# A graph network of four layers on one core: loop bodies of eight groups in the attention passes, and two biases of the edge network moved off TensorE

### What is the reference?

```python
# layer 3, twice (hops)
a_input = concat([ent[head], ent[tail]])            # per edge
e = leaky_relu(sum(a_input @ W * relation_emb[edge_type]), 0.2)
m = segment_max(e, head); ex = exp(e - m[head])
alpha = ex / segment_sum(ex, head)[head]
ent = l2_normalize(segment_sum(ent[tail] * alpha, head) + ent)
# layer 4
h = relu(concat([x[dst], edge_attr]) @ W1 + b1)     # 96 -> 64
m = relu(h @ W2 + b2)                               # 64 -> 64
x = segment_sum(m, dst) / max(count, 1) + x
```

### What does the change do?

In the attention passes TensorE and VectorE get loop bodies of eight groups, as an inner loop of two halves inside the old loop; the number of the message buffer, which goes round after sixteen groups, is computed in registers. GpSimd waits for the gathers itself and passes one count on, and the types are staged for four groups at a time. In the edge pass b1 is added to the node table once, b2 is added to every message on VectorE, into a buffer in SBUF that ScalarE and VectorE then read, and both three-row products go; `rest` and `low_part` come one step later. TensorE's loop there stays at sixteen groups.

```diff
+def schedule_halves(eng, n, lead, extra, step):
+
+    for t in range(16):
+        step(t, t % 8, t // 8, t // 8 % 2)
+    loops = (n - lead) // 16 - 1
+    with eng.Fori(0, loops, 1) as i:
+        with eng.Fori(0, 2, 1) as h:
+            for u in range(8):
+                step(i * 16 + h * 8 + (16 + u), u, i * 2 + h + 2, h)
+    for t in range(16 * (loops + 1), n + extra):
+        step(t, t % 8, t // 8, t // 8 % 2)
+
+
+def slot(t, k, u, h):
+
+    if static(t):
+        return (t + k) // 4 % 4
+    n = (u + k) // 4
+    return {-1: h * -2 + 3, 0: h * 2, 1: h * 2 + 1, 2: h * -2 + 2}[n]
...
-        wts = {n: sb(f"w_{n}", list(A[n].shape)) for n in ("w0a", "w0b", "w3a", "w3b", "w3c", "b3a", "b3c", "WT", "relT")}
-        bias = {n: sb(f"b_{n}", [P, D]) for n in ("b0a", "b0b")}
+        wts = {n: sb(f"w_{n}", list(A[n].shape)) for n in ("w0a", "w0b", "w3a", "w3b", "w3c", "WT", "relT")}
+        bias = {n: sb(f"b_{n}", [P, D]) for n in ("b0a", "b0b", "b3a", "b3c")}
...
-        relf_a = [lay.take(8 * C) for _ in range(2)]
+        relf_a = [lay.take(4 * C) for _ in range(2)]
+        MaV = work_sb[:, 0:16 * C * WA].rearrange("p (f g j w) -> p f g j w", f=4, g=4, j=C)
...
+                        pool.wait_ge(s_ag[u], d0 + 64 * (turn + 1))
+                        pool.sem_inc(q["mg"], 1)
                     schedule(pool, QG, 4, 0, 0, step)
-                    for f in range(4):
-                        pool.wait_ge(s_ag[f], d0 + 64 * (QG // 4))
...
-                        if u % 8 == 4 and there(t + 4, NG):
-                            act.wait_ge(q["sel"], C * (b0 + t - 4))
-                            types(turn * 2 + u // 8 + 1, (u // 8 + 1) % 2)
+                        if u % 4 == 2 and there(t + 6, NG):
+                            act.wait_ge(q["sel"], C * (b0 + t + 2))
+                            types(turn * 4 + (u + 6) // 4, (u + 6) // 4 % 2)
...
-                    def weighted_sum(t, u):
-                        m = Ma[(u % 16) // 4][:, (u % 4) * C * WA:(u % 4 + 1) * C * WA]
+                    def weighted_sum(t, u, f):
                         pe.wait_ge(q["sw"], b0 + t + 1)
                         if there(t - 2, NG):
                             pe.wait_ge(q["acc"], b0 + t - 1)
                         for j in range(C):
                             last = nc.tensor.matmul(ps[6 + u % 2][:, 0:D + 1], SW[u % 2][:, j * P:(j + 1) * P],
-                                                    m[:, j * WA:j * WA + D + 1], start=(j == 0), stop=(j == C - 1))
+                                                    MaV[:, bass.ds(f, 1), u % 4, j, 0:D + 1], start=(j == 0), stop=(j == C - 1))
...
-                    def step(t, u, turn):
+                    def step(t, u, turn, h):
                         if there(t - 2, NG):
-                            score_rows(t - 2, u + 14)
+                            score_rows(t - 2, u + 6)
                         if there(t - 4, NG):
-                            weighted_sum(t - 4, u + 12)
+                            weighted_sum(t - 4, u + 4, slot(t, -4, u, h))
                         if there(t - 3, NG):
-                            turn_weights(t - 3, u + 13)
+                            turn_weights(t - 3, u + 5)
                         if there(t, NG):
                             near_part(t, u, turn)
-                    schedule(pe, NG, 16, 0, 4, step)
+                    schedule_halves(pe, NG, 0, 4, step)
...
-                    def add_far(t, u, turn):
+                    def add_far(t, u, turn, f):
                         if u % 4 == 0:
-                            dve.wait_ge(s_ag[u // 4], d0 + 64 * (turn + 1))
+                            dve.wait_ge(q["mg"], i0 + turn * 2 + u // 4 + 1)
                         dve.wait_ge(q["sel"], C * (b0 + t + 1))
-                        m = Ma[u // 4][:, (u % 4) * C * WA:(u % 4 + 1) * C * WA]
                         nc.vector.scalar_tensor_tensor(
-                            out=x4[u % 2], in0=pe4[u % 2], scalar=-1.0,
-                            in1=m.rearrange("p (j w) -> p j w", w=WA)[:, :, WA - 1], op0=ALU.mult, op1=ALU.subtract
+                            out=x4[u % 2].unsqueeze(1), in0=pe4[u % 2].unsqueeze(1), scalar=-1.0,
+                            in1=MaV[:, bass.ds(f, 1), u % 4, :, WA - 1], op0=ALU.mult, op1=ALU.subtract
...
-                        u2, u3, u4 = (u + 2) % 16, (u + 3) % 16, (u + 4) % 16
+                    def step(t, u, turn, h):
+                        u2, u3, u4 = (u + 2) % 8, (u + 3) % 8, (u + 4) % 8
                         if there(t + 4, NG):
-                            select(t + 4, u4, turn + (u + 4) // 16)
+                            select(t + 4, u4, turn + (u + 4) // 8)
                         if there(t, NG):
                             add(t, u)
                         if there(t + 4, NG):
-                            add_far(t + 4, u4, turn + (u + 4) // 16)
+                            add_far(t + 4, u4, turn + (u + 4) // 8, slot(t, 4, u, h))
...
-                        step(t, t % 16, -1)
-                    schedule(dve, NG, 16, 4, 0, step)
+                        step(t, t % 8, -1, 1)
+                    schedule_halves(dve, NG, 4, 0, step)
...
+                    def with_bias(t, u):
+                        dve.wait_ge(q["m"], t + 1)
+                        if there(t - 2, NG):
+                            dve.wait_ge(q["rest"], t - 1)
+                        nc.vector.tensor_tensor(msg3[u % 2].rearrange("p (j w) -> p j w", w=D),
+                                                ps[4 + u % 2][:, 0:C * D].rearrange("p (j w) -> p j w", w=D),
+                                                bias["b3c"][:].unsqueeze(1).to_broadcast([P, C, D]), ALU.add
+                                                ).then_inc(q["pre"], 1)
+
                     def rest(t, u):
 
                         dve.wait_ge(q["hi"], t + 1)
@@ -1653,7 +1680,7 @@
                             dve.wait_ge(q["lo"], t - 1)
                         nc.vector.scalar_tensor_tensor(
                             out=left[u % 2].rearrange("p (j w) -> p j w", w=D),
-                            in0=ps[4 + u % 2][:, 0:C * D].rearrange("p (j w) -> p j w", w=D), scalar=0.0,
+                            in0=msg3[u % 2].rearrange("p (j w) -> p j w", w=D), scalar=0.0,
                             in1=ME[u % 4][:, :, 0:D], op0=ALU.max, op1=ALU.subtract).then_inc(q["rest"], 1)
...
-                            rest(t + 4, u + 4)
+                            with_bias(t + 4, u + 4)
+                        if there(t + 3, NG):
+                            rest(t + 3, u + 3)
                         if there(t, NG):
                             dve.wait_ge(q["out"], t + 1)
                             if there(t - 2, NG):
@@ -1680,8 +1709,8 @@
                                                     AX, ALU.add).then_inc(q["sum"], 1)
                         if there(t + 4, NG):
                             one_hots(t + 4, u + 4)
-                        if there(t + 3, NG):
-                            low_part(t + 3, u + 3)
+                        if there(t + 2, NG):
+                            low_part(t + 2, u + 2)
...
-                        act.wait_ge(q["m"], t + 1)
+                        act.wait_ge(q["pre"], t + 1)
                         if there(t - 4, NG):
                             act.wait_ge(q["out"], t - 3)
-                        nc.scalar.activation(ME[u % 4][:, :, 0:D], ps[4 + u % 2][:, 0:C * D].rearrange(
-                            "p (j w) -> p j w", w=D), ACT.Relu).then_inc(q["hi"], 1)
+                        nc.scalar.activation(ME[u % 4][:, :, 0:D], msg3[u % 2].rearrange("p (j w) -> p j w", w=D),
+                                             ACT.Relu).then_inc(q["hi"], 1)
...
-                        nc.tensor.matmul(ps[2 + u % 2][:, 0:2 * P], b1[:, 0:P], ones3[:], start=True, stop=False)
+                        e = OH_m[(u % 8) // 4][:, (u % 4) * C * P:(u % 4 + 1) * C * P].rearrange(
+                            "p (h s e) -> p s h e", h=2, s=2)
+                        for s in range(2):
+                            nc.tensor.matmul(ps[2 + u % 2][s * D:(s + 1) * D, 0:2 * P], own_u[u % 4][:, 0:D], e[:, s],
+                                             start=True, stop=False)
                         for h in range(2):
                             nc.tensor.matmul(ps[2 + u % 2][:, h * P:(h + 1) * P], wts["w3b"][:, h * P:(h + 1) * P],
                                              eaT[u % 4], start=False, stop=False)
-                        e = OH_m[(u % 8) // 4][:, (u % 4) * C * P:(u % 4 + 1) * C * P].rearrange(
-                            "p (h s e) -> p s h e", h=2, s=2)
                         for s in range(2):
-                            for j in range(3):
+                            for j in range(1, 3):
                                 last = nc.tensor.matmul(ps[2 + u % 2][s * D:(s + 1) * D, 0:2 * P],
```

(50 more changed lines are left out.)

### Where does the old version spend its time?

One profiled execution on the slowest core, in us unless ns is written; L12 is line 12 of the kernel. 1 busy time (PEld: TensorE's weight loads), 2 busy tenths in 40 slices (PEclk: granted clock), 3 DMA queues, 4 the chain that ended last, 5 costly groups with the idle time before them and its releaser, 6 DMA issues. The chain is left out here.

```text
span 17115.6 us, 361104 instructions
## 1 busy us (share of the span) xinstructions
PE 11759.2 (69%) x80912; PEld 9128.9 (53%) x80913; DVE 12224.2 (71%) x55073; ACT 6594.9 (39%) x16986; POOL 6134.4 (36%) x6549
## 2 busy tenths in 40 slices
PE   2677773266567547656655754888887888868998
PEld 2566663234544334433433433877777766756665
DVE  5766664367867876787787787778786777775666
ACT  0122220054046016205404600766665655644444
POOL 0577776603711730470271173233331233310000
PEclk9655555576578567657756755999998989978999
DMA  4011113576555557664554453843335633322222
GB/s 194 19 27 27 27 27 108 149 274 238 154 126 181 156 114 272 199 149 145 168 156 133 175 156 88 252 141 94 93 92 160 204 87 88 87 62 60 73 72 64
DMA packets 1294270, 2178.65 MB, mean 127 GB/s; under 512 B 169896, under 2 KB 945006, under 8 KB 1293550
## 3 DMA queue, kind: packets, MB, share of 16 engines
q1 hardware_dynamic: 999918, 1423.27, 24.8%
q0 software_dynamic: 293888, 751.22, 17.8%
HBM read 1193.72 MB, written 980.15 MB: 127 GB/s over the span
## 5 line engine op out<-in xcount | busy, mean ns | idle before, releaser
L1011 POOL DMA_INDIRECT work<-msg,gidx x2720 | 2624.2, 965 | 4511.9 <-ACT gidx L1000 3780.7
L1077 PE MATMUL ps<-work,za 128*128 128x192 bf16 x10880 | 1815.9, 343 | 1806.1 <-DVE za L1029 1091.3
L958 DVE TENSOR_SCALAR work<-ps,iota_p 128x512 bf16<-128x512 f32 x2720 | 1986.9, 749 | 1016.4 <-PE ps L905 988.2
L968 ACT CAST work<-ps 128x768 bf16<-128x768 f32 x2720 | 2111.4, 800 | 1072.4 <-PE ps L944 1031.6
L1077 PEld LDWEIGHTS ps<-work,za 128*128 128x128 bf16 x10880 | 1267.2, 130 | 2207.5 <-DVE za L1029 1216.8
L944 PE MATMUL ps<-za,work 128*128 x10880 | 1749.0, 297 | 624.8 <-DVE work L958 518.0
L1029 DVE TENSOR_SCALAR za<-iota,za 128x128 bf16<-128x128 bf16 x10880 | 2145.9, 286 | 33.3 <-ACT za L1003 33.3
L944 PEld LDWEIGHTS ps<-za,work 128*128 128x128 bf16 x10880 | 1089.7, 115 | 1511.7 <-issue 1383.6
L1332 POOL DMA_INDIRECT work<-msg,gidx x1088 | 1028.2, 945 | 2207.7 <-ACT gidx L1342 1940.3
L568 POOL DMA_INDIRECT rec_a<-work x1568 | 1557.7, 993 | 506.9 <-issue 476.5
L1448 DVE SCALAR_TENSOR_TENSOR work<-work,ps 128x96 f32<-128x96 f32 x4352 | 1110.6, 311 | 640.3 <-issue 355.8
(11 more groups left out here) (285 smaller groups left out, 23341.9 us busy)
## 6 DMA issues: line engine op xcount, KB each, us to landing
msg<-work SPq DMA_DIRECT2D x1360, 384.0 KB, 2.4
work<-oh_kept_b SPq DMA_DIRECT2D x408, 512.0 KB, 4.3
msg<-work SPq DMA_DIRECT2D x544, 264.0 KB, 3.5
za<-oh_kept_a SPq DMA_DIRECT2D x272, 512.0 KB, 3.9
oh_kept_a<-work SPq DMA_DIRECT2D x272, 256.0 KB, 2.5
oh_kept_b<-work SPq DMA_DIRECT2D x272, 256.0 KB, 2.5
work<-msg,gidx POOLq DMA_INDIRECT x3808
rec_a<-nodes SPq DMA_DIRECT2D x68, 576.0 KB, 16.4
```

The source lines that it names most:

```text
L958: nc.vector.tensor_scalar(oht(u), row_bank[u % 4], iota_p[:], None, ALU.is_equal).then_inc(q["oht"], 1)
L968: nc.scalar.copy(EV[u // 2][:, (u % 2) * C * W3:(u % 2 + 1) * C * W3].rearrange("p (h w) -> p h w", h=2), ps2[1 + u % 2][:].rearrange("p ( ...
L1011: pool.indirect_dma_start(M[u][:, k * C * W3:(k + 1) * C * W3], None, msg3[:, :], bass.IndirectOffsetOnAxis(gidx[u][:, k:k + 1], 0)).then_ ...
L1077: last = nc.tensor.matmul(ps[4 + u % 4][:, 0:W3], S[u % 4][:, j * P:(j + 1) * P], m[:, j * W3:(j + 1) * W3], start=(j == 0), stop=(j == C ...
```

### How fast was the old version?

| what | value |
|---|---|
| time, median of 3 runs | 17117.7 us (17109.35 to 17128.87) |
| profiled execution | 17117.83 us, span 17115.6 us |
| PE (TensorE matmul) busy | 11759.2 us, 69% |
| PEld (TensorE weight load) busy | 9128.9 us, 53% |
| DVE (VectorE) busy | 12224.2 us, 71% |
| ACT (ScalarE) busy | 6594.9 us, 39% |
| POOL (GpSimd) busy | 6134.4 us, 36% |
| idle of DVE before L1448 (the attention passes' select) | 640.3 us, of which issue 355.8 |
| mean granted TensorE clock | 0.744 of full speed |

### What was expected?

TensorE was taken to bound the edge pass, and VectorE's idle at its long loop's return to slow the attention hops. 17118 - 245 (edge pass) - 370 (hops) = about 16500 us, range 16270 to 16840.

### Faster or slower?

Faster: a run takes 2.9% less time than it did.

The changed kernel takes 16635.58 us, the median of 4 runs (16604.52 to 16649.33), beside 17123.28 us for the kernel before: a ratio of 0.9713, 95% interval 0.9696 to 0.973. That is 488 us less, where 618 us less was forecast; the time lies inside the range of 16270 to 16840 us.

A forecast was written before the change was run, and what follows sets the result against it.

The forecast's parts named there:

- The idle at the return is a cost of the long body, not of each trip, so halving removes most of it.: VectorE's attention loop: about 7 us idle per sixteen-group trip comes from a long body; halving it should remove most.
- The rival, a price per trip that doubles and makes 17230 us: Attention loop: idle paid per trip whatever the length, so the 356 us doubles; about 17230 us, slower given 0.06.
- The second hop is slower than the first and gains more.: Attention passes: 3.07 us a group in hop two against 2.87; savings of 0.57 against 0.37 us a group.
- The hops fall to 2.5 us a group and give 0.13 back, 370 us less.: Attention passes: 510 us saved at 2.5 us a group, less 140 us for register work and TensorE idle, leaving 370.
- The starting values, 2.87 and 3.07: Attention passes before the change: us a group, from 1230 / 429 in the first hop and 1216 / 397 in the second.
- the forecast's 2.63: Attention passes after the change: us a group, from 2.5 reached plus the 0.13 expected to be given back.
- TensorE bounds the edge pass, and stays the bound once VectorE has one more operation.: Edge pass: TensorE busy 1535 of 1540 us; VectorE rises from 1.78 to 2.2 us a group, below TensorE's 2.4.
- The two three-row products hold TensorE for their loads and the idle ahead of them, 0.45 us a group for both, 245 us.: Edge pass: removing both bias products frees 0.45 of the 0.48 us a group on the load path, 245 us over 544.
- the 0.27 that its rows had shown: Edge pass: b2 product's load path time a group, busy and idle, from 31.9 + 62.1 us over 352 groups.
- b1's rows had shown 0.21: Edge pass: b1 product's load path time a group, busy and idle, from 31.8 + 42.4 us over 352 groups.

### Why was the prediction right, and where it missed?

**The main cause: VectorE's loop over the attention groups was long enough that its code was fetched anew on every trip, and halving the body ended that.** This holds for the hops (the two attention passes), which gave 299 of the 472 us that the three stages lost; the other 174 us came from the edge pass, where TensorE, busy for 1535 of 1540 us, lost two three-row products. In the kernel before, the instruction queue moved 166 packets of about 8.2 KB in the first hop and 196 in the second, over 32 trips each, and VectorE stood idle 4.2 and 6.9 us a trip at the loop's return for nothing else that the profile shows. With both loops at eight groups it moved 10 and 9. With VectorE's loop alone put back at sixteen groups the packets came back (166 in each hop), the hops grew from 1445.8 and 1463.0 to 1566.8 and 1573.3 us, and the kernel from 16636 to 16866 us. With TensorE's loop alone put back the packets stayed at 10 and 9 and the kernel took 16630 us. Only bodies of eight and of sixteen groups were run, so at which length the refetch begins is not known.

The Trainium skill, "Runtime: NRT & Kernel Launch", section "Instruction fetch mechanics", says that an engine reads its code from a small memory of two 16 KiB blocks (four times as much for TensorE), refilled in sequence by its own DMA queue, and that a taken branch to a block outside that window waits for the fetch. The trace agrees in kind: with the long body five or six packets of 8.2 KB a trip, 41 to 49 KB, arrived and VectorE stood idle at its return, and TensorE, whose body of sixteen groups has 640 records to VectorE's 240, was not refetched. No run here measured either memory's size, or how many bytes a body has.

**Step by step.**

- *The idle at the return is a cost of the long body, not of each trip, so halving removes most of it.* Right. There are twice as many trips now, and the idle for nothing shown ahead of the select fell from 221.1 to 18.8 us in the second hop. The rival, a price per trip that doubles and makes 17230 us, is refuted by the same number.
- *The second hop is slower than the first and gains more.* Right in direction (191 and 108 us, where 239 and 131 us follow from the forecast's figures a group), but that the second hop had so much to lose is luck of place. With VectorE's loop put back at sixteen groups inside the changed kernel the second hop took 1573 us and not 1654. And the kernel before with nothing but 64 small fills ahead of its loops ran its second hop in 1557.8 us and its first in 1601.8. So some 81 us of the 191 were the price of where the long body lay in the kernel before; at another place it would have cost that much less, and halving would have gained only about 110 us.
- *The hops fall to 2.5 us a group and give 0.13 back, 370 us less.* The mechanism was right, the size off: they take 2.66 and 2.69 us a group, 299 us less. VectorE's own busy time rose from 2.33 to 2.38 us a group in the second hop, and VectorE has a new wait of 27 to 28 us a hop for ScalarE's copy of the types. With TensorE's loop alone back at sixteen groups the hops were 17 and 24 us shorter, in one execution; the medians do not show it. The starting values, 2.87 and 3.07, were also read from part of each hop; the whole hops took 1553.3 / 544 = 2.86 and 1654.3 / 544 = 3.04 us. That is some 22 of the 71 us that were missing; the rest is that the hops end at 2.66 and 2.69 us and not at the forecast's 2.63.
- *TensorE bounds the edge pass, and stays the bound once VectorE has one more operation.* Right: TensorE was busy 1346 of 1350 us after, VectorE 1141.
- *The two three-row products hold TensorE for their loads and the idle ahead of them, 0.45 us a group for both, 245 us.* This term was mis-sized, by 71 us as the hops' was: 174 us, 0.32 us a group. With b1's product alone gone the edge pass fell from 1540.3 to 1487.1 us, with b2's gone too to 1366.7. b2's 0.22 us a group is most of the 0.27 that its rows had shown, of which 0.14 was a wait for ScalarE that need not go with the product. b1's rows had shown 0.21, and its product gave only 0.10, since the change also split the six products with the node table, two ahead of the attribute products and four behind, and such a run of products has 0.12 us of idle load path ahead of it. With the six together the edge pass took 1294.0 us, 73 us less than with the split, and 246 us less than before. That this last number is so close to the 245 of the forecast is in part luck, as b2's product gave less than its rows had shown. The forecast counted what the diff removes from that path and not what its new order adds.

The Trainium skill, "TensorEngine Tiling (Array Packing)", section "Key Properties", says that a change of tiling mode drains the engine. The products with the node table use half of the array's columns (128*64 in the records), all others here the whole; between half and whole the kernel before changed twice a group, the changed one four times, and with the six together it is twice again. The 73 us, 0.13 us a group for two changes, agree with it. The products that stand between are f32 and these bf16, but the type is not what costs: with the six together a group has as many changes of type as with the six split, and whole-array products of one type behind those of the other left the load path idle for 0.01 us a group. The three-row products, which use the whole of the columns but three rows, had 0.12 us of idle behind them as well (63.3 us over 528 groups).

The edge pass did not depend on what was changed ahead of it: with the edge network's part alone the kernel took 16966 us, 176 us less, and its edge pass 1366.5 us.

### What carries over to other kernels?

When an engine idles for nothing that the profile shows, once per trip of a loop, count the instruction queue's packets in that stretch: five or six a trip, as here, mean that the body is fetched anew, and the body to shorten is that of the engine that idles, here VectorE's and not TensorE's longer one. Before a product is priced off TensorE, write out the order of products that the new code leaves, as places where half-array and whole-array products alternate cost something too, here 0.13 us a group for two of them. And when two uses of one loop differ in speed, as the two hops did by 100 us, suspect the place of the code before the data.

### What did the runs show of the hardware that was not expected?

- A loop's time can hang on the amount of code ahead of it: 64 instructions more ahead of an unchanged loop moved one hop by +48.5 us and the other by -96.5 us (1553.3 to 1601.8, 1654.3 to 1557.8).
- The refetch was cheap in bandwidth and dear in time: 1.61 MB in a hop, 0.3% of the DMA engines, beside 221 us in which VectorE stood idle.
- TensorE's body of sixteen groups, 640 records a trip, drew about 10 packets in a whole hop, as its body of eight did.
- The mean granted TensorE clock of the second hop rose from 0.90 to 0.97 of full speed (2.4 GHz) when the idle spells went, and TensorE's busy time fell from 1342.5 to 1254.1 us. With VectorE's long loop alone put back the clock was 0.92 again, so the rise goes with that loop; what the clock gave of the gain by itself no run here shows.
- The mean clock of a whole execution says little of its time here: an execution of the kernel before at 0.742 took 17118 us, ten others at 0.82 to 0.83 took 17081 to 17146 us.
- A change of type between whole-array products left TensorE's load path idle for 0.01 us a group, a change between half and whole array 0.12 to 0.20 us.
